# Table gathers in groups within the third layer's steps and the fourth layer's cells, with waits for landing between the return's quarters and at the loop's end

### What does this kernel compute?

```python
x = x + tanh(g[0]) * L0_xattn(layernorm(x), ctx)      # mixture of experts, two of eight for each token
x = x + tanh(g[1]) * L0_ffn(layernorm(x))             # a quantised two-matrix network
x = x + tanh(g[2]) * L1_xattn(layernorm(x), ctx)      # blockwise attention, 16 heads
x = x + tanh(g[3]) * L1_ffn(layernorm(x))             # 8 components, the best chosen per element
x = x + tanh(g[4]) * L2_xattn(layernorm(x), ctx, itok)
...
# inside L2_xattn: a table of positions is gathered by the index itok (128 x 128)
pos_emb = rpe[hops]                                   # 128 x 128 rows of 128 numbers
pe = pos_emb.reshape(Sq, Sq, NH, DH)
k_hop = jnp.einsum('bhvc,vmhc->bhvm', qh, pe)
```

### Which lines change?

In layer 0, 12 table gathers instead of 16 stand ahead of the return, with a wait for landing after each group of four. In the return, POOL waits before each quarter until the quarter before it has landed (before: one wait, ahead of the fourth quarter, for the first). After the return come 8 table gathers instead of 6, with a wait for the group before at each group's start. The steps of layer 2 take 3 gathers in the first eight and 2 in the last seven; the remaining 58 are issued as 4 or 3 in each cell of layer 3, after its selection.

```diff
--- before.py
+++ after.py
@@ -383,11 +383,13 @@
                                             in_offset=bass.IndirectOffsetOnAxis(ap=gidx[:, g:g + 1], axis=0)).then_inc(s_xg[i % RX], 16)
             for v in range(EARLY, IN_L0):
                 pool_gather(pool, v)
+                if v % VG == VG - 1:
+                    pool_landed(pool, v // VG)
             for k in range(RY):
                 pool.wait_ge(s_ys[k], 16 * len(range(k, NT, RY)))
             for c in range(NCH):
-                if c == 3:
-                    pool.wait_ge(s_xg[0], returned(0))
+                if c:
+                    pool.wait_ge(s_xg[(c - 1) % 3], returned(c - 1))
                 for b in range(c * BC, (c + 1) * BC):
                     for j in range(PICKS):
                         at = j * B + b
@@ -1144,6 +1146,8 @@
         def pool_layer2(pool, link):
             pool_queries(pool, 0)
             for v in range(IN_L0, IN_L1):
+                if v % VG == 0:
+                    pool_landed(pool, v // VG - 1)
                 pool_gather(pool, v)
             pool.wait_ge(R0["dve_step"], DVE_ROWS + 2 * NCH)
             pool.wait_ge(A2["kblk"], KS - 1)
@@ -1151,13 +1155,15 @@
                 if b + KS - 1 < B:
                     pool_keys(pool, b + KS - 1)
                 if b:
-                    for v in range(IN_L1 + PER_STEP * (b - 1), IN_L1 + PER_STEP * b):
+                    for v in range(IN_L1 + sum(IN_STEP[:b]), IN_L1 + sum(IN_STEP[:b + 1])):
                         if v == 64:
                             pool.wait_ge(R0["pe_step"], PE_ROWS + 2 * NCH)
                         pool_gather(pool, v)
                     pool_queries(pool, b)
-            for v in range(IN_L1 + PER_STEP * (B - 1), S):
-                pool_gather(pool, v)
+            for k in range(NC * NCH // 2):
+                pool.wait_ge(F3["sel"], k + 1)
+                for v in range(IN_L2 + sum(IN_CELL[:k]), IN_L2 + sum(IN_CELL[:k + 1])):
+                    pool_gather(pool, v)
 
         def act_queries(act, c):
             act.wait_ge(A2["proj_ps"], 2 * NCH + c + 1)
@@ -1421,10 +1427,15 @@
 
         QR = 4
         EARLY = 12
-        PER_STEP = 3
-        IN_L0 = EARLY + 16
-        IN_L1 = IN_L0 + 6
+        IN_L0 = EARLY + 12
+        IN_L1 = IN_L0 + 8
+        IN_STEP = [0] + [3] * (B // 2) + [2] * (B // 2 - 1)
+        IN_L2 = IN_L1 + sum(IN_STEP)
+        IN_CELL = [4 if k % 5 < 3 else 3 for k in range(NC * NCH // 2)]
         qhalf = big[:, 0:QR * NH2 // 2 * S].rearrange("p (r n) -> p r n", r=QR)
+
+        def pool_landed(pool, g):
+            pool.wait_ge(s_pos[g % 2], 16 * VG * (g // 2 + 1))
 
         def pool_gather(pool, v):
             g = v // VG
```

### What did one profiled run look like?

How to read it: one execution, slowest core, us unless ns; L and a number is a source line. 1 busy time by engine, 2 the same in 40 slices (tenths; PEclk the granted TensorE clock), 3 DMA queues, 4 the chain that set the end, 5 groups by cost and what they waited for, 6 DMA issues and landing times.

```text
span 762.5 us, 13544 instructions
## 1 busy us (share of the span) xinstructions
PE 665.2 (87%) x4975; PEld 452.5 (59%) x4975; DVE 555.7 (73%) x1050; ACT 523.8 (69%) x1070; POOL 327.6 (43%) x308
## 2 busy tenths in 40 slices
PE   5378989588899999998799999987999998888967
PEld 5157877233455554544796666646888786666622
DVE  5869996677788837888756788869883346666777
ACT  4775762577677754557537777767885689999877
POOL 4576676778888877750000000169960040000000
PEclk8589999899999999999699999999999999999989
DMA  8426582115311111110000000520000000000001
GB/s 302 155 61 179 134 136 75 55 48 60 53 34 33 33 51 48 48 35 1 1 1 1 1 1 1 199 81 1 1 1 2 1 1 0 1 2 1 0 1 55
DMA packets 24864, 36.10 MB, mean 47 GB/s; under 512 B 5368, under 2 KB 14848, under 8 KB 24800
## 3 DMA queue, kind: packets, MB, share of 16 engines
q1 hardware_dynamic: 18208, 21.73, 10.0%
q0 software_dynamic: 6592, 13.51, 7.7%
HBM read 30.11 MB, written 5.11 MB: 46 GB/s over the span
## 4 chain that ended last, share of the span: by engine, by line
PE 58%; ACT 14%; DVE 13%; POOL 6%; issue 5%; DMA 3%; SPq 0%; ACTq 0%; DVEq 0%; POOLq 0%
PE ps L1294 7%; PE ps L1500 4%; PE ps L1537 3%; PE ps L1957 3%; PE ps L2006 3%; PE ps L2270 3%; POOL pe L1433 3%; PE ps L1528 3%; POOL big L1115 3%; ACT big L2326 2%; PE ps L1518 2%; PE ps L215 2%; PE ps L211 2%; PE ps L1449 2%; DMA pe<-normed_rows,pe 2%
## 5 line engine op out<-in xcount | busy, mean ns | idle before, releaser
L1433 POOL DMA_INDIRECT pe<-in_rpe,idx x128 | 130.0, 1016 | 36.2 <-issue 35.5
L1896 POOL TENSOR_SCALAR big<-big,wcols 128x256 f32<-128x256 f32 x1 | 1.1, 1062 | 152.7 <-DMA big<-in_l3f_w 152.7
L382 POOL DMA_INDIRECT pe<-normed_rows,pe x46 | 48.5, 1054 | 24.9 <-issue 10.4
L1294 PE MATMUL ps<-nT,l1f_w 128*128 128x512 f32 x128 | 58.1, 592 | 0.0
L519 ACT ACTIVATE pe<-ps,wcols 128x256 f32<-128x256 f32 x92 | 38.6, 477 | 21.9 <-PE ps L426 21.9
L1640 ACT ACTIVATE big<-ps,small 128x128 f32<-128x128 f32 x128 | 34.8, 383 | 17.4 <-PE ps L1528 17.4
L1177 ACT ACTIVATE big<-ps 128x1024 f32<-128x1024 f32 x32 | 32.7, 1020 | 16.3 <-PE ps L985 16.1
L1326 ACT ACTIVATE big<-ps,wcols 128x1024 f32<-128x1024 f32 x16 | 17.9, 1116 | 35.0 <-PE ps L1294 35.0
L2270 PEld LDWEIGHTS ps<-big,pe 128*128 128x128 f32 x288 | 34.3, 192 | 11.9 <-ACT big L2318 5.9
L1195 DVE TENSOR_REDUCE small<-ps 128x16 f32<-128x1024 f32 x32 | 38.3, 1217 | 3.4 <-PE ps L979 3.1
L426 PE MATMUL ps<-big 128*128 128x256 f16 x276 | 35.3, 279 | 6.1 <-DVE big L572 4.6
(11 more groups left out here) (418 smaller groups left out, 1957.7 us busy)
## 6 DMA issues: line engine op xcount, KB each, us to landing
pe<-in_l2f_w SPq DMA_DIRECT2D x16, 256.0 KB, 6.5
tile_results<-big SPq DMA_DIRECT2D x23, 128.0 KB
pe<-in_xrow SPq DMA_DIRECT2D x4, 512.0 KB, 5.2
big<-in_l0x_w SPq DMA_DIRECT2D x8, 256.0 KB, 6.8
pe<-in_rpe,idx POOLq DMA_INDIRECT x128
cT<-in_cT SPq DMA_DIRECT2D x2, 512.0 KB, 4.4
nT<-in_l0x_w SPq DMA_DIRECT2D x4, 256.0 KB, 7.6
vx<-in_l0x_w SPq DMA_DIRECT2D x4, 256.0 KB, 8.9
```

The costliest lines, as they stand in the source:

```text
L382: pool.indirect_dma_start(out=xg16[:, i % RX, h, :, :].rearrange("p r n -> p (r n)"), out_offset=None, in_=xrows_d, in_offset=bass.Indirec ...
L1294: mm = te.matmul(bank(at + r), l1f_w[:, w * D:(w + 1) * D], nT[:, cs(2 * (k // NC) + r)], start=True, stop=True)
L1433: pool.indirect_dma_start(out=pe[:, v * D:(v + 1) * D], out_offset=None, in_=ins["rpe"], in_offset=bass.IndirectOffsetOnAxis(ap=idx[:, v:v ...
```

### How long did it take before?

| | |
|---|---|
| time, median of 3 runs | 771.56 us (767.47 to 772.57) |
| the profiled execution's own time | 764.4 us |
| its span | 762.5 us |
| PE busy | 665.2 us (87%) |
| DVE busy | 555.7 us (73%) |
| ACT busy | 523.8 us (69%) |
| POOL busy | 327.6 us (43%) |
| table gathers, 128 of them | 130.0 us on POOL, mean 1016 ns |
| the return's first gather, last gather | start at 122.96 us and 161.85 us |
| layer 3's matmuls (L1294), first and last start in the chain of waits | 284.54 us and 353.86 us |
| PE busy in 208 to 261 us, in 284 to 356 us | 49.41 of 53 us, 72.00 of 72 us |

### What was predicted before the run?

It took POOL to pace the return and TensorE to be busy throughout layer 3. A 3.7 us loss at layer 2's entry less 1.0 us gained in layer 2 made it 2.7 us slower: 774.3 us, range 769 to 780.

### Did it help?

The kernel now needs 3.1% more time.

The changed kernel takes 794.27 us (median of 10 runs, 787.58 to 798.08) against 771.38 us before (10 runs, 764.06 to 772.85). The ratio is 1.031 with a 95% interval of 1.027 to 1.035: 22.9 us slower.

The account below looks back on a forecast made before the run.

Parts of the forecast that it names:

- 58 gathers last 72.5 us, no loss: Layer 3: 58 gathers from the first selection near 286 us land near 360 us, before the last groups' turns at 361.80.
- a drop of TensorE's clock in the wider gaps, or the last table groups landing after they are wanted, some 5 us more: The forecast's way to a much slower kernel, some 5 us more; slower by over 1% was given 0.14.
- Two gathers a step gain 1.0 us in layer 2.: Layer 2: POOL costs 2.0 us now; two gathers cut its step to 5.3 us, 1.0 us of loss stays, 1.0 gained.
- The waits between the quarters cost 3.7 us.: Return: three waits, 1.3 us more each, delay the fourth quarter's sum 4.0 us; slack absorbs 0.3, layer 2 starts 3.7 late.
- The landing waits in layer 0 cost nothing.: Layer 0: the landing waits use the gap that four fewer gathers (5 us) leave, at no cost.
- the strongest way to the other side: Later quarters only fill gaps of layer 1 and POOL's whole 2.0 us in layer 2 comes back: about 770.5 us.

### Why was the prediction wrong?

The prediction was 774.3 us in a range of 769 to 780, within 1% as the likeliest outcome. Measured were 794.3 us.

**Main cause.** GpSimd issues 128 gathers that fill the position table for layer 4. The change leaves 58 table gathers instead of 49 for layer 3 and lets none start before that layer's first selection, for which GpSimd stood idle for 24.85 us. Taking only the waits for the selections out of the changed kernel brought it from 794.3 to 780.8 us: 13.5 of the 22.9 us. In the trace the stretch from layer 3's first matmul to layer 4's first product with the table is 102.65 us with these waits, 88.76 us without them and 90.22 us before. TensorE idled there for 10.98 and 2.42 us until the last gathers had landed. A second pair of kernels that differ in these waits alone, with the return and layer 0 as before and 56 gathers left for layer 3, took 789.4 and 777.1 us: 12.3 us.

**The step that failed: "58 gathers last 72.5 us, no loss".** The forecast let 58 gathers start at layer 3's first selection and land just before TensorE wants the last of them. The start was placed rightly. The duration was not: 58 gathers took 92.9 us, 20.4 us more than 1.25 us each. In layer 3 up to every third gather, 13 of the 58, lies under one of VectorE's predicated copies (1.36 us) and takes 1.5 to 1.96 us instead of 0.94, 9.9 us in excess. The trace of the kernel before had nine such rows in its unbroken run (1.48 us at 294.19, 1.91 us at 332.95), where they cost nothing: its 49 gathers took 66.95 us, 1.37 us each, and 58 at that rate would already have taken 79 us. In the changed kernel the run, so stretched, reaches VectorE's two groups of twelve spreads at the start of layer 4, and two gathers are held for 6.62 and 5.76 us, 10.5 us in excess. The split between copies and spreads is read from the traces; no run moved either. An estimate from these rows: without the 10.5 us the last gather would have landed at about 389 us, still after 383.8 us, where TensorE had turned all that had landed. The forecast had the table landed 2 us before it was wanted, a margin in which a rate read from another stretch could not be trusted. The forecast's warning, "a drop of TensorE's clock in the wider gaps, or the last table groups landing after they are wanted, some 5 us more", named the place and undersized it. Both came together: behind the late groups the granted clock was 0.50 from 387 to 410 us. With the selection waits alone put into the kernel before, and 49 gathers behind them, the last ended 2.1 us before the spreads, and the kernel took 769.0 us against 771.6: there the wait cost nothing.

The Trainium skill, "SBUF — State Buffer", section "SBUF: two separate sides", calls the port pair of VectorE and GpSimd an exclusive lock that blocks GpSimd from writing the descriptors of its own DMAs while VectorE runs in a two-port mode. In the end times the trace agrees: both held gathers end 0.12 us after the last of the twelve spreads. Where the page has the lock held for one instruction, a gather was held here until the whole group of twelve was over. In which mode the twelve ran, no trace here shows. Its next section, "A bandwidth-pool intuition that's wrong (but worth ruling out)", gives, for a DMA held by one VectorE copy, a release about 115 ns behind VectorE's end; the 0.12 us agree with it.

**"Two gathers a step gain 1.0 us in layer 2."** Wrong in sign. The forecast took 5.76 us as TensorE's own pace for a step and called the other 2.0 us of seven steps GpSimd's cost. Most of it was not. Steps of 6.01 us stand among those of 5.76 us in all eight traces, with three gathers a step and with two. Of the seven steps that the forecast counted five are such, 1.25 us in all, and only the last, of 6.48 us, waited for GpSimd: TensorE idled 1.26 us there, where 0.54 us are usual. With the lighter steps that one took 5.76 us, but a layer-norm product of VectorE that took 1.16 us in place of 0.68 made the next one 6.5 us, so the 0.7 us did not come back. From the fifth step's values matmul to layer 3 the trace has 70.55 us before and 75.02 us after, and 4.4 us of the difference are one step's excess. In that step the shorter GpSimd work had moved its two spreads (a block's queries and keys laid out over the heads) onto VectorE's product for a chunk's layer norm, which grew from 0.68 to 3.57 us. TensorE waited 3.08 us and its clock fell to the lower level (granted 0.50 from 258.6 to 260.5 us). With the new step counts alone put into the kernel before, it took 777.1 us against 771.6, 5.5 us slower, and the product took 3.56 us there as well.

**"The waits between the quarters cost 3.7 us."** Right in kind, a little short in size. With them alone put into the kernel before, layer 2 was entered 4.4 us late in the trace, and the kernel took 776.8 us against 770.8: 6.0 us, with an interval of 4.2 to 9.4 us that leaves the 3.7 us just outside. Each wait cost 1.4 to 1.6 us where 1.3 was estimated.

**"The landing waits in layer 0 cost nothing."** Right in one trace and wrong in two: the return began at 122.87, 124.58 and 124.89 us in kernels with these waits, at 122.1 to 123.0 in the five without them. In the full change one wait for a landing took 5.20 us. No run took these waits away by themselves.

Taken singly, the parts are 13.5 us for the selection waits (out of the full change), 5.5 us for the step counts and 6.0 us for the quarters' waits (each into the kernel before). Their sum, 25.0, is 2 us over the measured 22.9, within the intervals. The claim about the strongest way to the other side, 770.5 us, had little support: of the assumed 2.0 us only 0.7 existed.

### What carries over to other kernels?

A spread-out background job has a deadline: count from the consumer back, with the duration that its pieces have in the stretch where they will run, not with the shortest. Here a wait that was free with 49 pieces behind it cost 12 to 14 us with 56 and 58, where the run then reached a block of VectorE work in which single gathers were held for 6 us. And a lighter step on GpSimd is no gain in itself: look at which of VectorE's instructions its elementwise work will then start beside.

### What did the runs show of the hardware?

A group of twelve VectorE `tensor_scalar` instructions (128x512, SBUF to SBUF, 6.2 us in all) kept one indirect DMA issue on GpSimd from finishing until the whole group was over, in each of the three traces where they met: 6.62, 6.63 and 6.62 us for the first group, 5.76, 5.88 and 5.84 us for the second, against 0.94 us alone. No gather got through between two of the twelve.

In the other direction, two back-to-back GpSimd `tensor_tensor` spreads stretched a VectorE `tensor_tensor` on SBUF operands from 0.68 us to 3.56 or 3.57 us, and to 3.74 and 4.00 us with the selection waits left out of the change. In these cases it ended 0.55 or 0.56 us behind the last spread, although it had begun 0.10 to 0.54 us ahead of the first.

In four of the eight traces TensorE paused for 4.10 to 4.93 us in the middle of a group of matmuls early in layer 2, with no wait that the profile shows (in the changed kernel at 203.11 us, between the second and third of eight short matmuls). The traces that lack it, of the kernel before (764.4 us) among them, come from four different kernels, so it does not follow one edit. What causes it stays open.
